# Two projections of the second token group in three fp32r passes, and a new order of the last activations and scans

## The diff under test

The weights W_k and W_r join those that have a high and a low fp32r part. For group B alone, the products with them run in three passes. ScalarE rounds both weights ahead of group B's gelu and the two inputs behind it (into the tiles that held the high and low parts of the transposed tokens); VectorE subtracts for the four low parts between z of group A and its split. On ScalarE the tanh of the last input-gate channel moves behind beta's roots, the square of k and a table load. On VectorE the gating and the scan of group B alternate channel by channel.

```diff
-    SPLIT = ("Wi", "Wg", "lru_Wi", "lru_Wg", "Wo")
+    SPLIT = ("Wi", "Wg", "lru_Wi", "lru_Wg", "Wo", "W_k", "W_r")
...
+        xk_lo = sb("xk_lo", [P, KD, T], F32R)
+        xr_lo = sb("xr_lo", [P, KD, T], F32R)
...  TensorE, project_k (project_r likewise, with W_r, xt_lo, xr_lo)
                     pe.wait_ge(rg_taken[0], 2)
                     pe.wait_ge(rg_taken[1], 2)
+                    pe.wait_ge(w_lo_ready["W_k"], 1)
+                    pe.wait_ge(xk_hi_ready, 1)
                 pe.wait_ge(xk_ready, g + 1)
                 for c in range(KD):
-                    last = full_product(k_psum[g][:, c, :], "W_k", c, xk)
+                    if g == A:
+                        last = full_product(k_psum[g][:, c, :], "W_k", c, xk)
+                    else:
+                        last = product(k_psum[g][:, c, :], "W_k", c, xt_hi, xk_lo, xk_lo_ready if c == 0 else None, 1)
...  ScalarE
             preload_table(ACT.Gelu, 5)
+            round_weight("W_k")
+            round_weight("W_r")
             gelu_gate(B)
+            act.wait_ge(xk_ready, 2)
+            nc.scalar.activation(xt_hi[:, :, :], xk[:, :, :], ACT.Copy).then_inc(xk_hi_ready, 1)
+            act.wait_ge(xr_ready, 2)
+            nc.scalar.activation(xt_lo[:, :, :], xr[:, :, :], ACT.Copy).then_inc(xr_hi_ready, 1)
             preload_table(ACT.Exp, 6)
...
             tanh_input_gate(B, 1)
-            tanh_input_gate(B, 2)
             preload_table(ACT.Sqrt, 7)
             for c in range(KH):
                 beta(B, slice(c, c + 1)).then_inc(betaB_ready[c], 1)
             square_k(B)
             preload_table(ACT.Exp, 8)
+            tanh_input_gate(B, 2)
             tanh_receptance(B)
...  VectorE, behind z of group A
+            split_weight("W_k")
+            dve.wait_ge(xk_hi_ready, 1)
+            V.tensor_tensor(xk_lo[:, :, :], xk[:, :, :], xt_hi[:, :, :].bitcast(F32), ALU.subtract
+                            ).then_inc(xk_lo_ready, 1)
+            split_weight("W_r")
+            dve.wait_ge(xr_hi_ready, 1)
+            V.tensor_tensor(xr_lo[:, :, :], xr[:, :, :], xt_lo[:, :, :].bitcast(F32), ALU.subtract
+                            ).then_inc(xr_lo_ready, 1)
...  VectorE, gating and scans of group B
                                        op0=ALU.add, op1=ALU.mult).then_inc(xbB_ready[c], 1)
-            for c in range(KH):
                 dve.wait_ge(xbB_ready[c], 1)
                 V.tensor_tensor_scan(hb[B][:, c, :], alpha[B][:, c, :], hb[B][:, c, :], hb[A][:, c, T - 1:T],
                                      ALU.mult, ALU.add).then_inc(hB_ready[c], 1)
```

More of the change, by code:

```diff
@@ L219, in hawk_rwkv_block @@
         xr_ready = sem("xr_ready")
+        xk_hi_ready = sem("xk_hi_ready")
+        xk_lo_ready = sem("xk_lo_ready")
+        xr_hi_ready = sem("xr_hi_ready")
+        xr_lo_ready = sem("xr_lo_ready")
         u_ready = sems("u_ready", KH)
@@ L410, in project_r @@
                     pe.wait_ge(ig_taken[1], 2)
+                    pe.wait_ge(w_lo_ready["W_r"], 1)
+                    pe.wait_ge(xr_hi_ready, 1)
                 pe.wait_ge(xr_ready, g + 1)
                 for c in range(KD):
-                    last = full_product(r_psum[g][:, c, :], "W_r", c, xr)
+                    if g == A:
+                        last = full_product(r_psum[g][:, c, :], "W_r", c, xr)
+                    else:
+                        last = product(r_psum[g][:, c, :], "W_r", c, xt_lo, xr_lo, xr_lo_ready if c == 0 else None, 1)
                 last.then_inc(r_ready, 1)
```

## The program it belongs to

```python
xn = layernorm(x)                                   # x: (8, 1024, 256)
# branch 1 (hidden width 384)
gate, u = xn @ Wg.T, xn @ Wi.T
y  = causal_depthwise_conv4(u) + conv_b
ig = sigmoid(y @ lru_Wi.T + lru_bi)
rg = sigmoid(y @ lru_Wg.T + lru_bg)
alpha = exp(-8 * softplus(lam) * rg)
beta  = sqrt(1 - alpha**2 + 1e-6)
h  = scan(h[t] = alpha[t] * h[t-1] + beta * ig * y)
o1 = (gelu(gate) * h) @ Wo.T
# branch 2 (width 256)
prev = shift_by_one_token(xn)
xr, xk = mu_r * xn + (1 - mu_r) * prev, mu_k * xn + (1 - mu_k) * prev
o2 = sigmoid(xr @ W_r.T) * (relu(xk @ W_k.T)**2 @ W_v.T)
out = x + o1 + o2
```

## The kernel as it stood

| what | value |
|---|---|
| median of 3 runs | 87.2 us (87.13 to 87.82) |
| the profiled execution | 87.81 us |
| span of its slowest core | 86.0 us (cores from 85.0 to 86.0) |
| granted TensorE clock | 0.995 to 1.0 on all cores |
| TensorE busy | 80.1 us, 93% of the span |
| VectorE busy | 68.6 us, 80% |
| ScalarE busy | 59.4 us, 69% |
| GpSimd busy | 13.0 us, 15% |

### One profiled run, no edit

How to read it: one execution, slowest core, us unless ns; L and a number is a source line. 1 busy time by engine, 2 the same in 40 slices (tenths; PEclk the granted TensorE clock), 3 DMA queues, 4 the chain that set the end, 5 groups by cost and what they waited for, 6 DMA issues and landing times.

```text
span 86.0 us, 965 instructions; the slowest of 8 cores (85.0 to 86.0 us)
## 1 busy us (share of the span) xinstructions
PE 80.1 (93%) x326; PEld 58.8 (68%) x326; DVE 68.6 (80%) x115; ACT 59.4 (69%) x81; POOL 13.0 (15%) x29
## 2 busy tenths in 40 slices
PE   2988999999999998999999999999999999999940
PEld 2978998443878866888864778888874444588820
DVE  0077899999999949699579999999940799899830
ACT  6014896989799464997999997559979998034000
POOL 3000000079888840000000000000000000000000
PEclk9999999999999999999999999999999999999998
DMA  0997000677643056910000000000000000000373
GB/s 14 270 212 232 10 0 0 135 227 205 172 187 96 26 23 216 391 44 0 0 0 0 0 8 0 0 0 0 0 0 0 0 0 0 0 0 0 127 239 122
DMA packets 3140, 6.36 MB, mean 74 GB/s; under 512 B 448, under 2 KB 704, under 8 KB 3136
## 3 DMA queue, kind: packets, MB, share of 16 engines
q1 hardware_dynamic: 3136, 6.31, 26.0%
HBM read 5.26 MB, written 1.05 MB: 73 GB/s over the span
## 4 chain that ended last, share of the span: by engine, by line
PE 58%; POOL 13%; DVE 13%; DMA 4%; issue 4%; ACT 2%; POOLq 1%; DVEq 0%
PE psA L305 23%; PE psB L305 20%; POOL sp L918 5%; PE psC L482 5%; PE psB L482 5%; POOL sp L917 4%; DMA x_in<-x 4%; PE psC L305 4%; DVE stats L693 2%; DVE xk L737 2%; DVE xr L737 2%; PE psC L346 2%; DVE xt_lo L721 1%; DVE xr L730 1%; POOL sp L920 1%
## 5 line engine op out<-in xcount | busy, mean ns | idle before, releaser
L756 DVE SCALAR_TENSOR_TENSOR y<-u,par,y 128x512 f32<-128x512 f32 x18 | 12.7, 746 | 1.6 <-ACT y L564 1.5
L617 ACT ACT_TABLE_LOAD x9 | 11.5, 1283 | 0.9 <-PEq L975 0.7
L305 PE MATMUL psB<-ident 128*128 128x128 f32 x28 | 6.6, 427 | 1.5 <-POOL minus_half L929 1.5
L305 PE MATMUL psA<-xt_hi,w_hi 128*128 128x256 f32 (+1 forms) x24 | 7.2, 369 | 0.0
L305 PEld LDWEIGHTS psB<-ident 128*128 128x128 f32 x28 | 6.2, 332 | 1.5 <-POOL minus_half L929 1.5
L305 PE MATMUL psA<-y_hi,w_hi 128*128 128x512 f32 x18 | 7.1, 394 | 0.0
L305 PE MATMUL psA<-y_hi,w_lo 128*128 128x512 f32 x18 | 7.0, 390 | 0.0
L305 PE MATMUL psA<-xt_hi,w_lo 128*128 128x256 f32 (+1 forms) x24 | 6.4, 334 | 0.0
L693 DVE BATCH_NORM_STATS2 stats<-x_in 128x6 f32<-128x256 f32 x8 | 2.9, 414 | 3.5 <-DMA x_in<-x 3.5
L305 PE MATMUL psA<-xt_lo,w_hi 128*128 128x256 f32 (+1 forms) x24 | 5.5, 336 | 0.0
L305 PE MATMUL psA<-y_lo,w_hi 128*128 128x512 f32 x18 | 5.1, 390 | 0.0
(11 more groups left out here) (125 smaller groups left out, 193.1 us busy)
## 6 DMA issues: line engine op xcount, KB each, us to landing
x_in<-x SPq DMA_DIRECT2D x4, 256.0 KB, 3.2
x_in<-x_t SPq DMA_DIRECT2D x2, 512.0 KB, 4.9
z<-weights SPq DMA_DIRECT2D x2, 384.0 KB, 6.0
w_full<-weights SPq DMA_DIRECT2D x3, 256.0 KB, 2.7
out_t<-acc SPq DMA_DIRECT2D x3, 256.0 KB, 2.4
a<-weights SPq DMA_DIRECT2D x1, 576.0 KB, 4.6
hb<-weights SPq DMA_DIRECT2D x1, 576.0 KB, 4.8
w_full<-weights SPq DMA_DIRECT2D x1, 384.0 KB, 3.9
```

What stands on the lines that cost most here:

```text
L305: return nc.tensor.matmul(dst, lhs, rhs, start=start, stop=stop)
L617: nc.scalar.activation(table_probe[:, 1 + n:2 + n], table_probe[:, 0:1], function)
L756: V.scalar_tensor_tensor(out=y[:, c, :], in0=u[:, c, at:at + T], scalar=pcol("conv_w", c * TAPS + n), in1=y[:, c, :], op0=ALU.mult, op1=AL ...
```

## Measured

Change in run time: -1.2%.

The changed kernel took 86.49 us (median of nine runs, 86.18 at the fastest) where the kernel before took 87.56 us in the same comparison: a ratio of 0.9877, 95% interval 0.9841 to 0.9913. That is 1.2% faster, 1.08 us of 87.56. The forecast of a gain of 1.1 us holds; that its 86.1 us lies 0.4 us lower has to do with the kernel before, whose median was 87.2 us in the three runs that the forecast started from. Two of the nine runs of each kernel, and one of the ten of the run with the two moves alone further down, were slow by 6% or more and do not count in the ratios.

What follows compares the result with a forecast made beforehand. TensorE, gapless from 34 us to 82.8 us, was taken to bound the kernel. Two products saving 0.63 us each give 1.26 us; with a possible 0.2 us wait, the gain is about 1.1 us: 86.1 us, range 85.4 to 86.9 us.

Steps and rivals of the forecast that it cites:

- TensorE set the pace, and its saving reached the end: TensorE, gapless from 34 us to 82.8 us: two products shortened by 0.63 us each, 1.26 us in all.
- The price of a pass: Group B's W_k and W_r products: 1.40 us per output block in three fp32r passes, about 2.80 us instead of 3.43 us.
- The extra work on VectorE fits into its idle time: VectorE before the product of beta and y: 3.73 us of subtractions in 3.78 us idle, product starting near 67.1 us.
- VectorE's tail (gating, scans, and z, the product of the gate and the scanned h) ends where it did: VectorE at the end of group B: gating, scans and z end at the same time as before.
- The smallest term, a wait of 0.2 us for z's low part: TensorE at the last output product: reached 1.26 us earlier, it may wait 0.2 us for z's low part.
- ScalarE keeps up, because the last tanh moves: ScalarE in group B: tanh begin 0.5 us later, yet k's square ends near 69.5 us, before W_v's product at 69.9 us.
- The danger named, a third scan held by the last input-gate tanh: VectorE's third scan in group B: held 2 us by the late tanh, and z with it, giving about 88.0 us.

## Review

### Why the prediction was right

**TensorE set the pace, and its saving reached the end: right.** The main cause of the gain is that the products of the second group with W_k and W_r take 2.80 us each instead of 3.43 us, on an engine that works without a gap from 34 us to the end. That is 1.26 us; 1.19 us of it arrived in the trace between the start of W_k's product and VectorE's last operations (17.37 instead of 18.56 us), and the timed gain was 1.08 us of 87.56 us (ratio 0.9877, 0.9841 to 0.9913). With the two reorderings alone and the products left in plain fp32, the kernel took 87.43 us, 0.9993 of the kernel before: they are no gain by themselves, and the three-pass products, added to them, are.

**The price of a pass: right, from this kernel's own rows.** The forecast took 1.40 us for an output block from the projection of u, which has the same shapes, so 2.80 us for a product, and the trace has 2.80 us, a saving of 0.63 us each. The Trainium skill's "FP8 and Floating Point Precision", section "TensorE Precision Notes", says that true fp32 is four passes through the array; three of four would be 2.57 us, an estimate by that page, and a saving of 0.86 us for each product. The trace does not bear that estimate out: a matmul in fp32r goes at 2.80 / 12 = 0.233 us, where a quarter of a plain one is 3.43 / 16 = 0.214 us. The measured row decides.

**The extra work on VectorE fits into its idle time: right, within 0.3 us.** Forecast were 3.73 us of subtractions in a gap of 3.78 us; they took 3.47 us, and the product of beta and y began at 66.78 us where 67.1 us was forecast and 67.17 us was the start before.

**VectorE's tail (gating, scans, and z, the product of the gate and the scanned h) ends where it did: missed, by 0.5 us in the kernel's favour.** Counted from the first matmul of the second group's product with W_k (at 64.12 us before, 64.24 us after), the product of beta and y began at 2.54 us instead of 3.05 us. It could, because beta's roots began at 1.46 us instead of 2.31 us, without the last tanh ahead of them, and the subtractions were short. The low parts of z, the last operand of the last output product, then ended at 14.88 us instead of 15.41 us. With the tanh put back ahead of beta's roots these two stood at 3.05 and 15.42 us again.

**The smallest term, a wait of 0.2 us for z's low part, came out near by luck.** The last output product grew by 0.08 us, and in the changed kernel's timeline one of its weight loads (PEld) waits for that low part:

```profile
79.17 0.19 PEld L498 LDWEIGHTS psB<-y_lo,w_hi 128*128 128x128 f32 x1 [0.20 <-DVE y_lo L919]
```

With z 0.53 us later, where the forecast had it, the product would have grown by about 0.08 + 0.53 = 0.61 us, an estimate from these rows, and the gain would have been about 1.26 - 0.61 = 0.65 us instead of 1.1 us. So two steps were off, and the one made up for the other.

**ScalarE keeps up, because the last tanh moves: right, and by little.** Forecast was a delay of the tanh by 0.5 us, though its own terms, 3 us of copies against 1.9 and 0.5 us of idle time, leave 0.6 us; the traces show 0.47 us, or 0.35 us counted from the first matmul of W_k's product. The square of k, forecast for 69.5 us, ended at 69.63 us, 0.21 us ahead of the first matmul of W_v's product. Most of that is no slack: where this product waited for the square, with the tanh put back in its old place and with the pass of the low weight parts left out, its first matmul came 0.14 us behind the square's end, so less than 0.1 us was to spare. With the tanh put back in its old place, the product with W_v waited 0.63 us for the square and the kernel took 87.02 us, 0.6 us more by the ratios: about half of the gain.

**The danger named, a third scan held by the last input-gate tanh (now behind the square of k and a table load), did not come, but was one loop away.** That tanh ended at 71.72 us and its gating operation began at 72.41 us, behind the second scan. With all three gating operations ahead of the scans, as the kernel before had them, VectorE waited 1.95 us for that tanh and the kernel took 87.89 us (ratio 1.0037): the whole gain and a little more. A scan of 128x512 takes 1.28 us against 0.67 us for the gating of the same size; the Trainium skill's "DVE: opcode table, instruction layouts, handler registers and perf-mode slots", section "Datapath and trigger behaviour", paragraph "Feedback", says that the scan runs at half throughput, and the trace agrees. So the three scans are about two thirds of the gating and scanning (3.85 of 5.87 us), and scans that begin early hide a late input of the last one.

**What the forecast did not say: the room is used up.** With the pass of the low weight parts left out as well, 1.87 us less on TensorE, the product with W_v waited 1.62 us for the square of k, the stretch from the first matmul of W_k's product to VectorE's last operations stayed at 17.53 us (17.54 us with the pass), and the kernel took 86.15 us, a ratio of 0.9838 (0.9795 to 0.9881) that is not apart from the changed kernel's. In the changed kernel VectorE too has little idle time left: 16.39 us busy in the 17.4 us from W_k's product on, where the kernel before had 14.05 us in 18.6 us.

### What to carry to other kernels

When one engine runs without a gap, price a saving on it from a row of the same shape, and then follow each engine that must now be ready earlier: here a square of k with less than 0.1 us to spare, and the one tanh ahead of it, decided over half of 1.1 us. Moves in the order of other engines can be worth nothing alone and yet be what lets a saving through, so undo them one at a time from the changed kernel, not only add them to the old one. If an operand is made later, let the long serial operations that don't need it start first, channel by channel.

### What the runs showed of the hardware that was not expected

Three fp32r passes cost 82% of one plain fp32 product (2.80 of 3.43 us). The same kind of pass is also not one price: 18 matmuls of 128x512 took 4.20 us in the projection of u, 0.233 us each, and 27 took 6.12 us in the input gate, 0.227 us each, at the same granted clock (1.0 in both stretches). It is not the number of matmuls, as 18 took 4.09 us in the last output product of the kernel before, again 0.227 us each; why was not tried. A table load of ScalarE took 1.28 us; the one behind the square of k began 0.02 us after the square's end, and the activation behind it 0.01 us after its own; the Trainium skill's "ScalarE: Activation LUTs", section "What ACT_TABLE_LOAD costs", gives about 1283 ns for the load, which the trace confirms, and about 1380 ns more for a drain, which no trace here shows.
